# First stage of a four-stage kernel: output projection in plain fp32 products, bias as one product of two rows, input loaded twice, projection parts in another order

## The edit

The projection takes plain fp32 operands: two fp32 products take the place of six fp32r products for each half and part, and the copies and subtractions that made high and low halves are gone (three on ScalarE, three on GpSimd and one on VectorE for each batch, and those of the weights at the start), as is the addition of the bias on GpSimd. ScalarE copies hq_hat out of PSUM, and VectorE multiplies that copy. The bias comes in by a product of two rows (the bias' high and low part) with ones, 512 columns wide, that opens ps_out; what is added to ps_out is x itself, loaded a second time into xb. The order of the parts is now hc with wc, hq_hat, hc * hq_hat; the last half of the last part moves from the end of TensorE's step to the step after, behind the transposes of the next batch. The row of maxima is made by transposes. At the start ScalarE and VectorE wait for two loads in place of six; the rest is awaited ahead of the first `weights`.

```diff
-        wqv_hi = sb("wqv_hi", [P, 2 * DC, D], F32R)
-        wqv_lo = sb("wqv_lo", [P, 2 * DC, D], F32R)
-        bqv = sb("bqv", [P, HALVES, D], F32)
+        bqv, bqv_hi = sb("bqv", [BO_LO + 1, D], F32), sb("bqv_hi", [BO_LO + 1, D], F32R)
+        bqv_both = sb("bqv_both", [BO_LO + 1, HALVES, D], F32R)
...
-                wait_apart(sp, xs_done, t.n - 1, gate)
...
+            def load_again(t):
+                wait_apart(sp, xb_loaded[t.p], t.h * 16, gate)
+                wait_apart(sp, x1_done, t.n - 1, gate)
+                sp.dma_start(xb[t.p][:], a["x"][:, bass.ds(t.n * HALVES, HALVES), :]).then_inc(xb_loaded[t.p], 16)
+
             def first_loads():
                 load(At(0, 0, 0))
-                sp.dma_start(wqv[:], a["wqv"]).then_inc(s_par, 16)
-                sp.dma_start(bqv[:], a["bqv2"].partition_broadcast(P)).then_inc(s_par, 16)
-                sp.dma_start(router_w[:], a["router_w"]).then_inc(s_par, 16)
-                sp.dma_start(router_b[:], a["router_b"].partition_broadcast(P)).then_inc(s_par, 16)
+                sp.dma_start(wqv[:], a["wqv"]).then_inc(s_w, 16)
+                for r in (0, BO_LO):
+                    sp.dma_start(bqv[r:r + 1, :], a["bqv2"][0:1, :]).then_inc(s_w, 16)
+                sp.dma_start(router_w[:], a["router_w"]).then_inc(s_w, 16)
+                sp.dma_start(router_b[:], a["router_b"].partition_broadcast(P)).then_inc(s_w, 16)
                 load(At(1, 0, 1))
...
                            [(0, clear), (2, load_cn)],
-                           [],
+                           [(2.5, load_again)],
...
-            pool.wait_ge(s_par, 6 * 16)
-            pool.wait_ge(s_wqh, 1)
-            pool.tensor_tensor(wqv_lo[:], wqv[:, DC:3 * DC, :], wqv_hi[:], ALU.subtract).then_inc(s_wql, 1)
-
             pool.tensor_scalar(ones_two[:], zeros[0:BO_LO + 1, 0:P], 1.0, None, ALU.add).then_inc(s_two, 1)
-            pool.wait_ge(s_two, 1)
-
-            def split_enc(t):
-                pool.wait_ge(enc_sb, t.n + 1)
-                pool.wait_ge(enc_h, t.n + 1)
-                wait(pool, out_ps, t.n - 1)
-                pool.tensor_tensor(enc_lo[t.p][:], enc_t[t.p][:], enc_hi[t.p][:], ALU.subtract).then_inc(enc_l, 1)
-
-            def split_wc(t):
-                pool.wait_ge(wc_done, (t.n + 1) * DC)
-                pool.wait_ge(wch_done, t.n + 1)
-                wait(pool, out_ps, t.n - 1)
-                pool.tensor_tensor(wc_lo[t.p][:], wc[t.p][:], wc_hi[t.p][:], ALU.subtract).then_inc(wcl_done, 1)
-
-            def split_prod(t):
-                pool.wait_ge(pr_done, t.n + 1)
-                pool.wait_ge(prh_done, t.n + 1)
-                wait(pool, out_ps, t.n - 1)
-                pool.tensor_tensor(prod_lo[t.p][:], prod[t.p][:], prod_hi[t.p][:], ALU.subtract).then_inc(prl_done, 1)
-
-            def biased(t):
-                pool.wait_ge(loaded[t.p], (t.h + 1) * LOADS)
-                wait(pool, x1_done, t.n - 1)
-                pool.tensor_tensor(xb[t.p][:], x_in[t.p][:], bqv[:], ALU.add).then_inc(xs_done, 1)
-
-            pipelined(pool, [[],
-                             [(2, biased), (3, split_enc)],
-                             [(0, split_wc), (1, split_prod)]], BATCH)
...
-                    mm = pe.matmul(ps_row[0:1, s * P:(s + 1) * P], mx[t.p][:, s:s + 1], ident, start=True, stop=True)
+                    mm = pe.transpose(ps_row[0:1, s * P:(s + 1) * P], mx[t.p][:, s:s + 1], ident)
...
                 def step(t):
                     if part == 0:
                         if s == 0:
+                            if isinstance(t.n, int) and t.n == 0:
+                                pe.wait_ge(s_two, 1)
+                                pe.wait_ge(s_bq, BQ)
                             wait(pe, x1_done, t.n)
-                            pe.wait_ge(hqh_done, t.n + 1)
-                            pe.wait_ge(hql_done, t.n + 1)
-                            pe.wait_ge(s_wql, 1)
-                        xh, xl, wh, wl = hq_hi, hq_lo, wqv_hi[:, 0:DC], wqv_lo[:, 0:DC]
+                            pe.matmul(ps_out[:].rearrange("p s d -> p (s d)"), ones_two[:], bqv_both[:].rearrange("p s d -> p (s d)"),
+                                      start=True, stop=False, skip_group_check=True)
+                            pe.wait_ge(wc_done, (t.n + 1) * DC)
+                        x, w = enc_t[t.p], wc[t.p]
                     elif part == 1:
                         if s == 0:
-                            pe.wait_ge(prh_done, t.n + 1)
-                            pe.wait_ge(prl_done, t.n + 1)
-                        xh, xl, wh, wl = prod_hi, prod_lo, wqv_hi[:, DC:2 * DC], wqv_lo[:, DC:2 * DC]
+                            pe.wait_ge(hq_done, t.n + 1)
+                        x, w = hq[t.p], wqv[:, DC:2 * DC]
                     else:
                         if s == 0:
-                            pe.wait_ge(enc_l, t.n + 1)
-                            pe.wait_ge(wch_done, t.n + 1)
-                            pe.wait_ge(wcl_done, t.n + 1)
-                        xh, xl, wh, wl = enc_hi, enc_lo, wc_hi[t.p], wc_lo[t.p]
-                    n = 0
+                            pe.wait_ge(pr_done, t.n + 1)
+                        x, w = prod[t.p], wqv[:, 2 * DC:3 * DC]
                     for k in range(DC):
-                        for l, r in ((xh, wh), (xh, wl), (xl, wh)):
-                            mm = pe.matmul(ps_out[:, s, :], l[t.p][:, k, s * P:(s + 1) * P], r[:, k, :],
-                                           start=part == 0 and n == 0, stop=part == 2 and n == 3 * DC - 1)
-                            n += 1
+                        mm = pe.matmul(ps_out[:, s, :], x[:, k, s * P:(s + 1) * P], w[:, k, :],
+                                       start=False, stop=part == 2 and k == DC - 1, skip_group_check=True)
+                    if s == HALVES - 1 and part == 0:
+                        mm.then_inc(enc_used, 1)
                     if s == HALVES - 1 and part == 2:
                         mm.then_inc(out_ps, 1)
                 return step
...
             pipelined(pe, [[],
                            [(0, turn), (1, similarity), (4, peaks), (10, turn_probs), (11, spread), (12, attend)],
-                           [(2, project(0, 0)), (3, project(0, 1)), (5, project(0, 2)), (6, project(1, 0)), (8, project(1, 1)),
-                            (13, project(1, 2))],
-                           [(7, turn_x1), (9, router)]], BATCH)
+                           [(2, project(0, 0)), (3, project(0, 1)), (5, project(1, 0)), (6, project(1, 1)), (8, project(0, 2))],
+                           [(0.5, project(1, 2)), (7, turn_x1), (9, router)]], BATCH)
...
-            act.wait_ge(s_par, 6 * 16)
+            act.wait_ge(s_par, 2 * 16)
             act.wait_ge(s_prep, 4)
-            act.activation(wqv_hi[:], wqv[:, DC:3 * DC, :], ACT.Copy).then_inc(s_wqh, 1)
...
-                wait(act, enc_l, t.n - 1)
+                wait(act, enc_used, t.n - 1)
                 act.activation(enc_t[t.p][:], ps_enc[:], ACT.Copy).then_inc(enc_sb, 1)
-
-            def split_enc(t):
-                act.wait_ge(enc_sb, t.n + 1)
-                wait(act, out_ps, t.n - 1)
-                act.activation(enc_hi[t.p][:], enc_t[t.p][:], ACT.Copy).then_inc(enc_h, 1)
...
             def attended(t):
                 act.wait_ge(hq_ps, t.n + 1)
                 wait(act, out_ps, t.n - 1)
-                wait(act, hql_done, t.n - 1)
-                act.activation(hq_hi[t.p][:], ps_hq[:], ACT.Copy).then_inc(hqh_done, 1)
-
-            def product(t):
-                act.wait_ge(pr_done, t.n + 1)
-                wait(act, prl_done, t.n - 1)
-                act.activation(prod_hi[t.p][:], prod[t.p][:], ACT.Copy).then_inc(prh_done, 1)
-
-            def weights(t):
-                act.wait_ge(wc_done, (t.n + 1) * DC)
-                wait(act, wcl_done, t.n - 1)
-                act.activation(wc_hi[t.p][:], wc[t.p][:], ACT.Copy).then_inc(wch_done, 1)
...
-                            [(0, turned), (3, split_enc), (4, row_bias), (6, exps), (9, exps_row), (10, probs_t),
+                            [(0, turned), (4, row_bias), (6, exps), (9, exps_row), (10, probs_t),
                              (11, attended)],
-                            [(1, weights), (2, product)],
+                            [],
...
-            ve.wait_ge(s_par, 6 * 16)
+            ve.wait_ge(s_par, 2 * 16)
...
             def product(t):
 
-                ve.wait_ge(hqh_done, t.n + 1)
+                ve.wait_ge(hq_done, t.n + 1)
                 ve.wait_ge(enc_sb, t.n + 1)
-                wait(ve, prh_done, t.n - 1)
-                wait(ve, prl_done, t.n - 1)
-                ve.tensor_tensor(prod[t.p][:], ps_hq[:], enc_t[t.p][:], ALU.mult).then_inc(pr_done, 1)
                 wait(ve, out_ps, t.n - 1)
-                ve.tensor_tensor(hq_lo[t.p][:], ps_hq[:], hq_hi[t.p][:], ALU.subtract).then_inc(hql_done, 1)
```

(60 more changed lines are left out.)

## The program it belongs to

```python
# x: 16 batches of 256 tokens, 256 wide; ctx_1024: 16 batches of 120 rows, 256 wide
x = x + attend(layernorm(x), ctx_1024, w_sim, b_sim, W_qv, b_qv)
x = x + experts(layernorm(x), ...)      # 8 experts, two per token
x = x + heads(layernorm(x), ctx_1024, ...)
x = x + moe(layernorm(x), ...)          # 32 experts, four per token

def attend(hc, hq, w_sim, b_sim, W_qv, b_qv):
    Sim = (hc @ w1)[:, :, None] + (hq @ w2)[:, None, :] + einsum('bid,bjd->bij', hc * w3, hq) + b_sim[0]
    A = softmax(Sim, axis=2)
    hq_hat = einsum('bij,bjd->bid', A, hq)
    Batt = softmax(max(Sim, axis=2), axis=1)
    hc_hat = broadcast(einsum('bi,bid->bd', Batt, hc)[:, None, :])
    feats = concatenate([hc, hq_hat, hc * hq_hat, hc * hc_hat], axis=-1)
    return feats @ W_qv + b_qv
```

## Where the time went without the edit

| what | value |
|---|---|
| time, median of 3 | 1135.56 us (1134.2 to 1138.23) |
| the profiled execution | 1135.64 us, its span 1132.2 us |
| granted TensorE clock, mean of the profiled execution | 0.902 |
| busy over the span | PE 79%, PEld 65%, DVE 74%, ACT 53%, POOL 37% |
| the additions L729, one for each batch | 16, from 43.8 to 252.2 us |
| L636 alone, at 39.34 us | 0.16 us |
| last instruction of the first phase on DVE | about 261.4 us |

### Profiler output for the unedited kernel

The page is one execution under the profiler, slowest core; times in us unless marked ns, Lnnn a source line. Parts: engine busy times, 40 slices in busy tenths (PEclk is TensorE's granted clock), DMA queues, the critical chain, the costliest instruction groups (busy, mean ns, idle before and its releaser), DMA issues. The chain is left out here.

```text
span 1132.2 us, 22352 instructions
## 1 busy us (share of the span) xinstructions
PE 889.4 (79%) x6261; PEld 739.8 (65%) x6262; DVE 835.3 (74%) x2654; ACT 600.7 (53%) x2000; POOL 423.1 (37%) x372
## 2 busy tenths in 40 slices
PE   2888888865789999999468999899989942988810
PEld 1666666655679999999445666566666621977700
DVE  3898999977568888888365788888788882766625
ACT  2444444434544444433049998888789911765600
POOL 2333333320302111210241156556544364787840
PEclk9999999996989999999769999899799975999965
DMA  6244444416834333442321232222221012999879
GB/s 220 79 160 132 156 148 140 153 49 212 266 111 123 128 131 126 131 131 71 108 65 44 64 110 92 82 67 67 63 66 42 23 32 76 207 183 183 152 147 341
DMA packets 106130, 138.21 MB, mean 122 GB/s; under 512 B 17045, under 2 KB 88836, under 8 KB 103860
## 3 DMA queue, kind: packets, MB, share of 16 engines
q1 hardware_dynamic: 81332, 106.88, 29.6%
q0 software_dynamic: 20352, 26.01, 11.4%
q10 hardware_dynamic: 4352, 4.20, 1.1%
HBM read 76.97 MB, written 65.54 MB: 126 GB/s over the span
## 5 line engine op out<-in xcount | busy, mean ns | idle before, releaser
L1659 ACT ACTIVATE h_pr<-h_ps_s,h_mx 128x120 f32<-128x120 f32 x512 | 179.8, 384 | 19.7 <-DVE h_mx L1831 18.9
L1457 POOL DMA_INDIRECT rows_d<-h_row,h_dest x128 | 129.0, 1008 | 145.9 <-DVE h_dest L1975 109.5
L1659 ACT ACTIVATION_READ_ACCUMULATOR h_pr<-h_ps_s,h_mx 128x1 f32 x512 | 117.9, 231 | 0.0
L955 POOL DMA_INDIRECT e_xg_all<-xn_d,e_tok_of x40 | 44.7, 1118 | 194.2 <-DVE e_y_all L1289 150.7
L2102 POOL DMA_INDIRECT sums_d<-m_yo,m_tok x64 | 102.6, 1603 | 38.9 <-ACT m_yo L2185 16.5
L1116 ACT ACTIVATE e_hid_all<-e_ps_f,e_b 128x616 f32<-128x616 f32 x64 | 49.7, 777 | 89.8 <-PE e_ps_f L1022 49.3
L1831 DVE TENSOR_REDUCE h_mx<-h_ps_s 128x4 f32<-128x480 f32 x128 | 82.6, 648 | 18.9 <-PE h_ps_s L1521 18.6
L1533 PE MATMUL h_ps_p<-consts,h_pr 128*120 128x128 f32 x512 | 85.3, 292 | 9.3 <-ACT h_pt L1669 8.6
L1037 PE MATMUL e_ps_y<-e_fc_hi,e_hid_hi 128*128 128x256 f32 (+1 forms) x320 | 92.2, 288 | 0.3 <-DVE e_fc_lo L1250 0.3
L1669 ACT ACTIVATE h_pt<-h_ps_p 120x512 f32<-120x512 f32 x128 | 79.7, 622 | 18.4 <-PE h_ps_p L1533 17.8
L1037 PE MATMUL e_ps_y<-e_fc_lo,e_hid_hi 128*128 128x256 f32 (+1 forms) x320 | 89.2, 279 | 0.0
(11 more groups left out here) (299 smaller groups left out, 2687.0 us busy)
## 6 DMA issues: line engine op xcount, KB each, us to landing
e_fc<-in_fc_t SPq DMA_DIRECT2D x16, 1024.0 KB
rows_d<-a_empty_rows SPq DMA_DIRECT2D x32, 272.0 KB, 2.8
sums_d<-a_zeros SPq DMA_DIRECT2D x34, 256.0 KB, 3.3
m_xr<-rows_d SPq DMA_DIRECT2D x32, 272.0 KB, 3.4
m_part<-sums_d SPq DMA_DIRECT2D x32, 256.0 KB, 6.4
m_w<-in_moe_w SPq DMA_DIRECT2D x32, 192.0 KB, 3.8
y_d<-e_y_all SPq DMA_DIRECT2D x40, 128.0 KB, 1.7
a_x_in<-in_x SPq DMA_DIRECT2D x16, 256.0 KB, 3.1
```

Source lines behind the costliest of these rows:

```text
L955: pool.indirect_dma_start(xg[t.p][:, c, :], None, xn1_d, bass.IndirectOffsetOnAxis(ap=tok_of[:, n:n + 1], axis=0)).then_inc(gathered[t.p], 16)
L1457: pool.indirect_dma_start(rows_d, bass.IndirectOffsetOnAxis(ap=dest[t.n % 3][:, n:n + 1], axis=0), row[t.n % 3][:, n // TOP1, :], None, bo ...
L1659: act.activation(pr[n % 4][:, h, :], ps_s[n % 4][:, h * CTX:(h + 1) * CTX], ACT.Exp, bias=mx[n % 4][:, h:h + 1], accum_out=sums[t.p][:, s, ...
```

## Forecast, written ahead of the run

VectorE was taken to bound the first phase. Fifteen steps shorter by 1.8 us give 27, plus 4 at the start, minus 2 for the bias and 3 for the clock: 26 us less, so 1109 us, range 1097 to 1122.

## Measured

Change in run time: -3.8%.

| | before | after |
|---|---|---|
| time, median | 1136.89 us (1134.2 to 1143.77, 4 runs) | 1088.34 us (1082.48 to 1099.78, 4 runs) |
| the profiled execution, its span | 1135.64, 1132.2 us | 1087.86, 1085.3 us |
| mean granted clock of TensorE | 0.902 | 0.911 |

The change makes the kernel faster: the ratio, formed without the executions that ran at a lower granted clock, as the one of 1099.78 us did, is 0.962, 95% interval 0.954 to 0.970. The spans differ by 46.9 us.

The account below looks back on a forecast made before the run.

Parts of the forecast that it names:

- VectorE bounds the phase: First phase: VectorE busy 13.16 of 14 us, about one batch; the change would leave it about 10.7 us a batch.
- The two lines that the prediction showed for the held part: L636 and L675 on VectorE, read as held up while GpSimd runs: 0.56 and 0.78 us on average; L636 alone needs 0.16.
- TensorE, 1.3 us a batch dearer, then caps the step at 12.1 us: First phase: plain fp32 products, bias product and shorter maxima row add 1.3 us on TensorE; step 12.1 us instead of 13.9.
- a fuller TensorE is granted less clock: TensorE nearly full, so stretches at a lower granted clock cost in full what they cost in part before: 3 us back.
- the time was to end at 1145 us: Strongest opposite case: fuller TensorE gets less clock through the first phase, step becomes its 14.5 us; slower given 0.06.
- The start: VectorE waits until 11.74 us for the last of six loads; waiting for two gives back some 4 us.
- the joining of the bias: At the start, it takes 2 us of the 4 us that waiting for fewer loads gives back.
- The later phases untouched: Everything after the first phase was to stay as it was, with no gain or loss.
- help TensorE fill its gaps: TensorE's step: low-half wait goes, moved half part covers the transposed batch's copy; about 11.1 us without waits.

## Afterwards

### Why the prediction was right in its direction and cause, and too small

**Main cause.** GpSimd's four tensor operations a batch held VectorE, the engine that set the step of the first phase; the change takes them away. Put back into the changed kernel, with nobody waiting for their results, they lengthen the fifteen steps by 25.1 us; taken out of the old kernel, with all fp32r products kept, they shorten them by 28.4 of the 34.6 us that the whole change brings there (in steps at full clock alone, by 1.89 of 2.12 us a step). The Trainium skill, "SBUF — State Buffer", section "SBUF: two separate sides", says that VectorE and GpSimd share one pair of SBUF ports as an exclusive lock, held for a whole instruction, and that a VectorE operation asks for it in a two-port mode, or with two SBUF inputs against a GpSimd operation that reads SBUF. The traces agree: a scalar_tensor_tensor on two SBUF tiles took up to 1150 ns in place of 160, while the addition of a PSUM tile and an SBUF tile that closes a batch stayed at 676 to 693 ns in the kernel with GpSimd's work put back, although GpSimd was at work when it began in 15 of 16 cases.

**That VectorE bounds the phase, and by how much it is relieved: right.** The prediction gave it 2.4 us less a batch (1.8 held, 0.6 for a subtraction). Its busy time between the first and the last addition fell from 187.2 to 150.2 us, 2.5 us a batch: 1.9 of held time and 0.6 of the subtraction. The two lines that the prediction showed for the held part hold 1.5 us of it; the rest lies in two lines like the first.

**That TensorE, 1.3 us a batch dearer, then caps the step at 12.1 us: wrong, and the largest miss.** The prediction let only 1.8 of the 2.4 us through and took 3 us off for the clock, 24 us in all. The step fell from 13.89 to 11.59 us, 34.6 us over fifteen, nearly all that VectorE saved. With a third of the projection's passes left out, two steps at full clock took the same 23.33 us as with all of them, so TensorE's load isn't a cap. And it wasn't dearer in sum: its busy time went from 170.4 to 166.9 us. A plain fp32 pass follows the one before in about 0.21 us (four take 1.03 us, the last being 0.39 long), a bit less than the 0.23 taken from passes of the attention. That accounts for 0.4 us a batch of the forecast 1.3; no run shows where the rest went.

**That a fuller TensorE is granted less clock: wrong.** The granted clock between the additions was 0.96 before and 0.98 after, 1.00 with the last half of the projection at its old place, and 0.93 in the kernel with a third of the projection's passes left out. The forecast loss of 3 us didn't come; a step at full clock became 2.12 us shorter, 31.8 us over fifteen, and the higher granted clock accounts for about the other 2.8 us. That a step at a lower clock costs more was right: two steps of the kernel after at a granted clock of 0.87 took 12.95 and 12.93 us in place of 11.67. Nor did the case come in which the time was to end at 1145 us. These are single executions, and the clock differs from one to the next, so its share is partly luck.

**The start: right in kind, too small.** The prediction gave it 4 us less 2 for the joining of the bias; the first addition came 9.5 us earlier. Putting the waits for all loads back costs 5.3 us of it. Of the remaining 4.2 the traces show where some may lie, though no run parts it: held operations while the pipeline fills were not counted. The first normalisation took 1.83 us for its two operations and 0.73 after, with GpSimd adding the bias at that time, and the third batch's products with the context 2.62 us and 0.59 after. The joining of the bias did take 2.7 us of VectorE, from 20.21 to 22.88 us.

**The later phases untouched: nearly.** From the last addition to the end the span lost 2.8 us. That is within the scatter: in the profiled executions of all eight kernels, whose code is the same from there on, this part took 870.6 to 890.2 us.

**The order of the parts: little alone, some of it in the new kernel.** It was to help TensorE fill its gaps. In the old kernel the order alone gave a ratio of 0.998 (0.991 to 1.004): TensorE's wait for the product's low half (14.8 us in 160) went, and 15.1 us of waiting for VectorE's addition came in its place. In the new kernel, with the last half of the projection back at its old place, a step at full clock took 12.00 us in place of 11.67, which over fifteen steps is 5 us; the whole time didn't show it. Its other part, hc with wc ahead of hq_hat, wasn't tried by itself in the new kernel.

The prediction said 1109 us, a sum of 26 us less; the median was 1088.3, and 46.9 us less were measured in the spans: 10.6 of the miss in the steps, 7.5 at the start, 2.8 behind.

### What to carry to other kernels

Before a cost is put on the engine with the longest queue, look at shortest and longest duration of each small operation: one that takes 0.16 us and sometimes 1.15 is waiting inside its own busy time, here for an operation of GpSimd. Work moved to an idle GpSimd isn't free as long as VectorE is the bound. When the engine that bounds a step gets lighter, don't cap the gain by another's busy share: here a share of 96% proved no bound when a third of the projection's passes was taken away. And before two profiles are compared, look at their granted clocks: steps at full clock showed a difference of 0.33 us that the averages of 11.59 and 11.74 us nearly hid.

### What the runs showed of the hardware that was not expected

- A VectorE multiplication of 128x512 fp32 whose inputs both lay in SBUF took 668 to 1698 ns with GpSimd at work, and an addition of the same size with a PSUM input 676 to 693 ns. Copying the multiplication's operand out of PSUM first, as the change does, cost 8.2 us over fifteen batches in the kernel with GpSimd's work put back.
- bn_stats on an SBUF tile wasn't held: its 32 executions on the sum that closes a batch took 408 to 430 ns in the old kernel, where GpSimd was at work during most of them.
- A plain fp32 product of 256 columns runs as two passes 0.21 us apart, an fp32r product as one of 0.12 us. Three fp32r products (0.35 us) cost TensorE 0.07 us less than one plain fp32 product (0.42 us), but the halves that they need cost VectorE 0.68 us a batch, ScalarE three copies of 0.62 and GpSimd three subtractions of 1.27 to 1.29.
- Fewer products didn't bring a higher granted clock: 0.93 between the additions with eight passes fewer per batch, 0.98 and 1.00 with all of them, in one execution each. Over the whole launch, four executions with fewer passes had 0.896 to 0.904 and four of the changed kernel 0.893 to 0.913.
